# Third and fourth expert layers on chosen rows alone, and a rotation by head groups

**Profiler page.** The page is one execution under the profiler, slowest core; times in us unless marked ns, Lnnn a source line. Parts: engine busy times, 40 slices in busy tenths (PEclk is TensorE's granted clock), DMA queues, the critical chain, the costliest instruction groups (busy, mean ns, idle before and its releaser), DMA issues.

```text
span 2526.3 us, 35845 instructions
## 1 busy us (share of the span) xinstructions
PE 2212.2 (88%) x12067; PEld 1367.0 (54%) x12067; DVE 1495.6 (59%) x3289; ACT 1357.2 (54%) x2008; POOL 36.3 (1%) x43
## 2 busy tenths in 40 slices
PE   6999999754999999999259999699949999958997
PEld 2555555443666666665112222499925555547886
DVE  3777777424677767766772221422276666588887
ACT  3555555321555555655249999344335555545674
POOL 0000000041000000000000000000000000000000
PEclk9999999776999999999679999799959999968998
DMA  3000000112000000000000000000000000000000
GB/s 109 1 1 1 1 0 1 75 50 69 5 5 5 0 4 4 4 0 1 9 1 1 1 0 1 18 17 25 15 15 3 3 0 0 1 27 10 25 17 17
DMA packets 24193, 34.20 MB, mean 14 GB/s; under 512 B 4800, under 2 KB 17360, under 8 KB 23696
## 3 DMA queue, kind: packets, MB, share of 16 engines
q1 hardware_dynamic: 22928, 30.38, 3.8%
q0 software_dynamic: 1152, 2.39, 0.3%
HBM read 26.92 MB, written 5.85 MB: 13 GB/s over the span
## 4 chain that ended last, share of the span: by engine, by line
PE 80%; DVE 10%; ACT 4%; issue 3%; DMA 1%; POOL 1%; SPq 0%; DVEq 0%; ACTq 0%; POOLq 0%
PE ot L1078 11%; PE ot L1752 9%; PE s L1054 6%; PE s L1056 5%; PE s L663 5%; PE ot L674 5%; PE mm L1091 4%; PE mm L631 4%; PE ot L2440 4%; PE s L2465 4%; PE s L1742 2%; PE s L1743 2%; PE s L1744 2%; PE mm L1042 2%; PE mm L1044 2%
## 5 line engine op out<-in xcount | busy, mean ns | idle before, releaser
L1168 ACT ACTIVATE probs<-s,zeros 128x1024 f32<-128x1024 f32 (+4 forms) x384 | 347.1, 920 | 311.7 <-PE s L1056 186.7
L1237 DVE TENSOR_TENSOR big_c<-big_c,probs 128x1024 f32<-128x1024 f32 (+4 forms) x288 | 258.1, 896 | 86.6 <-ACT probs L1168 79.6
L1078 PE MATMUL ot<-probs,big_c 128*64 128x512 f32 (+2 forms) x1280 | 302.9, 575 | 0.0
L2518 ACT ACTIVATE probs<-s,zeros 128x1024 f32<-128x1024 f32 x256 | 267.5, 1113 | 60.3 <-PE s L2465 58.6
L1752 PEld LDWEIGHTS ot<-big_c,big_a 128*128 128x128 f32 x2048 | 237.3, 192 | 9.8 <-issue 5.6
L1752 PE MATMUL ot<-big_c,big_a 128*128 128x128 f32 x2048 | 238.9, 275 | 3.6 <-DVE big_a L1800 3.6
L1775 ACT ACTIVATE big_a<-s,big_c 128x512 f32<-128x512 f32 x256 | 176.2, 701 | 112.2 <-PE s L1744 112.0
L1905 DVE SCALAR_TENSOR_TENSOR res<-ot,small,res 128x128 f32<-128x128 f32 x256 | 71.9, 343 | 170.1 <-PE ot L1752 170.1
L663 PE MATMUL s<-q_ch,k_ch 128*128 128x512 f32 (+3 forms) x384 | 155.5, 505 | 0.0
L1054 PE MATMUL s<-a1d_q_rows,a1d_k_high 128*128 128x512 f32 (+3 forms) x384 | 155.1, 404 | 0.0
L768 ACT ACTIVATE probs<-s,zeros,half 128x1024 f32<-128x1024 f32 (+7 forms) x128 | 106.7, 834 | 89.1 <-PE s L663 80.0
(11 more groups left out here) (288 smaller groups left out, 3724.9 us busy)
## 6 DMA issues: line engine op xcount, KB each, us to landing
big_c<-in_f_w SPq DMA_DIRECT2D x16, 514.0 KB, 3.5
f_raw<-in_f_w SPq DMA_DIRECT2D x8, 514.0 KB, 7.7
big_b<-in_a_dup SPq DMA_DIRECT2D x8, 258.0 KB, 2.6
wide_w<-in_a_wqkv SPq DMA_DIRECT2D x1, 1536.0 KB, 7.8
f_rows<-zero_row SPq DMA_DIRECT2D x1, 1320.0 KB, 15.4
f_rows_in<-f_rows SPq DMA_DIRECT2D x4, 330.0 KB, 4.5
nrm_ch<-in_a_rope SPq DMA_DIRECT2D x1, 1024.0 KB, 9.8
f_outs<-zero_row SPq DMA_DIRECT2D x1, 1024.0 KB, 17.4
```

Source lines behind the costliest of these rows:

```text
L1078: ins = nc.tensor.matmul(ot[odd * DK:(odd + 1) * DK, a:z], v[:, b, k, h, :], probs[:, k % RING, a:z], start=(j == 0), stop=(k == last_key( ...
L1168: nc.scalar.activation(probs[:, k % RING, low:T], s[x][:, low:T], ACT.Exp, bias=zeros[:], scale=scale).then_inc(exp_done.sem, 1)
L1237: nc.vector.tensor_tensor(part, part, probs[:, k % RING, low_of(k):T], ALU.add).then_inc(summed.sem, 1)
L2518: nc.scalar.activation(probs[:, (k % 2) * G2 + h, :], s[i % 2][:], ACT.Exp, bias=zeros[:], scale=D2 ** -0.5).then_inc(exp_done.sem, 1)
```

**Starting point.**

| what | value |
|---|---|
| median time | 2525.11 us |
| time of the profiled execution | 2528.09 us |
| its span | 2526.3 us |
| PE busy | 2212.2 us (88%) |
| PE weight loads busy | 1367.0 us (54%) |
| DVE busy | 1495.6 us (59%) |
| ACT busy | 1357.2 us (54%) |
| POOL busy | 36.3 us (1%) |

**Task.**

```python
# sublayer 5
qkv = jnp.einsum('bnc,cd->bnd', x, w_qkv).reshape(B, N, 3, NUM_HEADS, HEAD_DIM)
q, k, v = (qkv[:, :, 0], qkv[:, :, 1], qkv[:, :, 2])
q, k = _rmsnorm(q, q_scale), _rmsnorm(k, k_scale)     # over each head's 8 numbers
q, k = _apply_rope(q, k)                              # x * cos + rot(x) * sin
...
# sublayer 6: every expert on every token, two of eight weights are not zero
logits = jnp.einsum('bsd,ed->bse', tgt, Wr) + br
top_v, top_i = jax.lax.top_k(logits, 2)
top_w = jax.nn.softmax(top_v, axis=-1)
router_w = jnp.sum(jax.nn.one_hot(top_i, n_exp) * top_w[..., None], axis=-2)
h = jax.nn.relu(jnp.einsum('bsd,efd->bsef', tgt, W1) + b1)      # F = 512
o = jnp.einsum('bsef,edf->bsed', h, W2) + b2
tgt2 = jnp.einsum('bsed,bse->bsd', o, router_w)
return _layer_norm(tgt + tgt2, gamma, beta)
...
# sublayer 8: the router is itself a layer of 512; the experts use selu
gate_logits = _ffn(xf, gate_wi, gate_bi, gate_wo, gate_bo)
topv, topi = jax.lax.top_k(gate_logits, K)
topv = topv / jnp.sum(topv, axis=-1, keepdims=True)
h = jax.nn.selu(jnp.einsum('nh,ehf->enf', xf, exp_wi) + exp_bi[:, None, :])
out_e = jnp.einsum('enf,efh->enh', h, exp_wo) + exp_bo[:, None, :]
out = jnp.einsum('enh,ne->nh', out_e, w)
```

**Change tried.** The two expert layers no longer run every expert on every tile. From the top two of each token VectorE works out a slot: per batch, rows are packed by expert into blocks of 128, each expert beginning a new block, 23 blocks per batch (46 in all). GpSimd scatters the rows into DRAM, they are loaded back in four parts per batch, and each block is computed with the weights of its expert, whose number TensorE reads from a table in SBUF. The rows are now the stationary operand of the first layer, so the hidden values are transposed before the second. Results are scattered by GpSimd to DRAM, loaded in token order and mixed. The DRAM lists are cleared at the start, and index tables are made once at the end of the first expert layer. In attention 2 norm and rotation work on four heads at a time, those of the next turn inside the loop, with the gains folded into the tables; the addition of the output bias moves behind the second split.

```diff
+SP_BLOCKS = 2 * T // P + E - 1
...
-        def experts(name, selu, used, at):
+        def sparse_experts(name, selu, choose, weigh, free, gate_over):
...
+            QUARTERS = [(0, 6), (6, 12), (12, 18), (18, SP_BLOCKS)]
+            G, PAIRS = B * SP_BLOCKS, SP_BLOCKS * B // 2
+            LAG = 2 if selu else 1
+            HID = 3
...
             def sync(sp):
-                if n_before:
-                    sp.wait_ge(norm_ready, n_before)
+                sp.wait_ge(*free)
+                for e in range(E):
+                    sp.dma_start(raw[:, e, :], d[name + "_w"][e][:, 0:2 * F]).then_inc(w_loaded.sem, 16)
+                with nc.allow_non_contiguous_dma(reason="four words of each row"):
+                    sp.dma_start(b1_cols[:].rearrange("p (e f) -> p e f", f=FC),
+                                 d[name + "_w"][:, :, 2 * F:2 * F + FC].rearrange("e p f -> p e f")
+                                 ).then_inc(w_loaded.sem, 16)
+                sp.wait_ge(norm_ready, n_before)
                 sp.dma_start(b2, d[name + "_b2"]).then_inc(b_loaded.sem, 16)
+                for h in range(B):
+                    wait_for(sp, sent[h], 16 * 2 * TB)
+                    for q, (a, z) in enumerate(QUARTERS):
+                        sp.dma_start(rows[:, h * SP_BLOCKS + a:h * SP_BLOCKS + z, :],
+                                     rows_in[h][a * P:z * P, :].rearrange("(t p) c -> p t c", p=P)
+                                     ).then_inc(rows_loaded[h][q].sem, 16)
+                for h in range(B):
+                    wait_for(sp, returned[h], 16 * SP_BLOCKS)
+                    for k in range(2):
+                        at = k * B * T + h * T
+                        sp.dma_start(back[h][:, k * TB:(k + 1) * TB, :], outs[at:at + T, :].rearrange(
+                            "(t p) c -> p t c", p=P)).then_inc(back_loaded[h].sem, 16)
...
+                gp.wait_ge(rows_cleared, 16 * 11)
...
+                for h in range(B):
+                    for t in range(TB):
+                        for k in range(2):
+                            gp.indirect_dma_start(
+                                out=rows_in[h], in_=x_row[:, h, k, t, :], in_offset=None,
+                                out_offset=bass.IndirectOffsetOnAxis(ap=slot_u[:, k, h * TB + t:h * TB + t + 1], axis=0)
+                            ).then_inc(sent[h].sem, 16)
+                for g in range(G):
+                    wait_for(gp, y_done, g // 2 + 1)
+                    gp.wait_ge(quarter_of(g).sem, quarter_of(g).here(0, 16))
+                    gp.indirect_dma_start(
+                        out=outs, out_offset=bass.IndirectOffsetOnAxis(ap=rows[:, g, D:D + 1].bitcast(U32), axis=0),
+                        in_=rows[:, g, 0:D], in_offset=None).then_inc(returned[g // SP_BLOCKS].sem, 16)
...
+                def turn_in(p):
+
+                    wait_for(pe, x_split, p - 1)
+                    for g in (2 * p, 2 * p + 1):
+                        pe.wait_ge(quarter_of(g).sem, quarter_of(g).here(0, 16))
+                        ins = nc.tensor.transpose(m(p)[:, g % 2 * P:(g % 2 + 1) * P], rows[:, g, 0:D], ident)
+                    ins.then_inc(x_turned.sem, 1)
+
+                def first_layer(g, e):
+
+                    wait_for(pe, x_split, g // 2 + 1)
+                    wait_for(pe, hid_raised, g - 1)
+                    of_block = slice(g % 2 * P, (g % 2 + 1) * P)
+                    high, low = w_high[:, bass.ds(e * F, F)], w_low[:, bass.ds(e * (2 * F), F)]
+                    nc.tensor.matmul(bank_of(g), x_high[:, g // 2 % 2, of_block], high, start=True, stop=False)
+                    nc.tensor.matmul(bank_of(g), x_low[:, g // 2 % 2, of_block], high, start=False, stop=False)
+                    nc.tensor.matmul(bank_of(g), x_high[:, g // 2 % 2, of_block], low, start=False, stop=False)
+                    nc.tensor.matmul(bank_of(g), picks[:, g, :].broadcast_to((P, P)), b1_rows[:], start=False, stop=True
+                                     ).then_inc(hid_ready.sem, 1)
+
+                def turn_hidden(g):
+
+                    wait_for(pe, hid_done, g + 1)
+                    wait_for(pe, hid_copied, g - 1)
+                    for f in range(FC):
+                        ins = nc.tensor.transpose(turned_bank(g)[:, f * P:(f + 1) * P], hid[:, g % HID, f * P:(f + 1) * P],
+                                                  ident)
+                    ins.then_inc(hid_turned.sem, 1)
+
+                def second_layer(g, e):
+
+                    wait_for(pe, hid_copied, g + 1)
+                    wait_for(pe, y_done, g // 2 - 1)
+                    for f in range(FC):
+                        ins = nc.tensor.matmul(ot[:, g // 2 % 2 * CH + g % 2 * P:g // 2 % 2 * CH + (g % 2 + 1) * P],
+                                               hid_t[:, g % 2, f, :],
+                                               raw[:].rearrange("p e n -> p (e n)")[:, bass.ds(e * (2 * F) + (F + f * D), D)],
+                                               start=(f == 0), stop=(f == FC - 1))
+                    ins.then_inc(y_ready.sem, 1)
+
+                wait_for(pe, picked, 1)
+                wait_for(pe, w_split, 1)
+                turn_in(0)
+                experts_of = {}
+                for g in range(G + LAG + 1):
+                    if g % 2 == 0 and g // 2 + 1 < PAIRS:
+                        turn_in(g // 2 + 1)
+                    if g < G:
+                        experts_of[g] = pe.value_load(block_expert[0:1, g:g + 1], min_val=0, max_val=E - 1)
+                        first_layer(g, experts_of[g])
+                    if 0 <= g - LAG < G:
+                        turn_hidden(g - LAG)
+                    if 0 <= g - LAG - 1 < G:
+                        second_layer(g - LAG - 1, experts_of[g - LAG - 1])
...
+                def combine(h):
+
+                    wait_for(dve, back_loaded[h], 32)
+                    for k in range(2):
+                        for t in range(TB):
+                            tile = h * TB + t
+                            ins = nc.vector.scalar_tensor_tensor(res[:, tile, :], back[h][:, k * TB + t, :],
+                                                                 col[:, 2 + k, tile, :], res[:, tile, :], ALU.mult, ALU.add)
+                        dve_step.done(dve, ins)
+
+                split_in(0)
+                for g in range(G + LAG):
+                    if g % 2 == 0 and g // 2 + 1 < PAIRS:
+                        split_in(g // 2 + 1)
+                    if g < G and selu:
+                        lower(g)
+                    if g - LAG >= 0:
+                        copy_hidden(g - LAG)
+                    if g == G - 5:
+                        combine(0)
+                combine(1)
...
+            sparse_experts("f3", True, choose, weigh, (norm_ready, count["norm"]), gate_over)
             norm(res, x_tok)
...
-            def rope(dve, b):
-
-                tiles = slice(b * TB, (b + 1) * TB)
-                dve.wait_ge(p_copied, (b + 1) * TB)
-                raw = qkv[:, tiles, 0:QK]
-                dve_step.done(dve, nc.vector.tensor_tensor(first_s, raw, raw, ALU.mult))
-                of_heads = first_s.rearrange("p t (h c) -> p t h c", c=D2)
-                ms = mean_sq[b].rearrange("p (t h) -> p t h", t=TB)
-                dve_step.done(dve, nc.vector.tensor_reduce(ms, of_heads, AX.X, ALU.add))
-                inverse_root(dve, roots[b], mean_sq[b], guess[b], 1.0 / D2, RMS_EPS)
-                heads_b = raw.rearrange("p t (h c) -> p t h c", c=D2)
-                dve_step.done(dve, nc.vector.tensor_tensor(
-                    first_s.rearrange("p t (h c) -> p t h c", c=D2), heads_b,
-                    roots[b].rearrange("p (t h) -> p t h", t=TB).unsqueeze(3).broadcast_to((P, TB, 2 * H2, D2)), ALU.mult))
...
+            def scale_heads(dve, turn, b):
+
+                for x in range(2):
+                    raw = raw_of(turn, b, x)
+                    ins = nc.vector.tensor_tensor(first_s[:, x], raw, raw, ALU.mult)
+                dve_step.done(dve, ins)
+                dve_step.done(dve, nc.vector.tensor_reduce(mean_sq, first_s.rearrange("p x t h c -> p (x t h) c"), AX.X,
+                                                           ALU.add))
+                inverse_root(dve, roots, mean_sq, guess, 1.0 / D2, RMS_EPS)
+                of_heads = roots.rearrange("p (x t h) -> p x t h", x=2, t=TB)
+                for x in range(2):
+                    ins = nc.vector.tensor_tensor(first_s[:, x], raw_of(turn, b, x),
+                                                  of_heads[:, x].unsqueeze(3).broadcast_to((P, TB, G2, D2)), ALU.mult)
+                dve_step.done(dve, ins)
+
+            def rotate_heads(dve, turn, b):
+
                 hc = D2 // 2
-                shape = (P, TB, 2 * H2, hc)
-                nc.vector.tensor_tensor(turned_s[:, :, :, 0:hc], of_heads[:, :, :, hc:D2],
```

(154 more changed lines are left out.)

317 lines of the change are left out of this document (241 added, 76 removed).

**Predicted.** TensorE was taken to bound the expert stages. About 16 us less in layer 3, 27 in layer 4 and 26 from the rotation, with 4 us for lists, were put at 65 to 75 us saved: 2450 us, range 2400 to 2515.

**After the run.** New time over old: 0.9593, so faster.

The changed kernel took 2421.47 us, the median of 4 runs (2420.51 to 2424.81), against 2525.57 us for the kernel before in the same measurement. The ratio is 0.9593, with a 95% interval of 0.9576 to 0.961: 104 us less. The profiled execution of the changed kernel has a span of 2422.8 us, 103.5 us under the 2526.3 us of before.

What follows compares the result with a forecast made beforehand.

Steps and rivals of the forecast that it cites:

- the price of a block: Expert layers 3 and 4: about 2.35 us of TensorE a block, 3.0 us with register load and waits; 138 us for 46 blocks.
- the half clock: Expert layers 3 and 4: TensorE, idle during the serial stretch, then starts at half clock, some 10 us more.
- The serial stretch in front: Before the expert blocks: about 9 us for slots, 16 scatters taking 20 us, first rows back 6.7 us after the last starts.
- The tail: Behind the last block: return scatter, 4.6 us load and mixing add 14 us; 8 us of bias products move out.
- The two layers: Expert layers as a whole: about 16 us less in layer 3 and 27 us less in layer 4.
- The rotation: Attention 2: a quarter comes first, the rest under a loop; about 13 us saved in front and 13 at the second half.
- The lists: The new lists, made once, cost 4 us.
- The other side: Register load blocks TensorE each block, clock stays half: 4.6 us a block, stages grow about 40 us, 2585 us; slower 0.10.

**Why the prediction was right, and where it was off.**

Forecast were 2450 us, with 2400 to 2515 as range; measured were 2421.47 us, 104 us under before where some 75 were forecast. The direction and the list of costs were right. Two sizes were too large, the price of a block and the half clock, and the sum was not carried out as it was set down.

- **Main cause.** The two expert layers were bound by TensorE, and they now compute 46 blocks of 128 rows in place of 128. From the first product to the last, layer 3 took 203.1 us before and 112.2 us after, with TensorE busy 110.52 of them, and layer 4 210.6 us before and 137.4 us after: 164 us less in both. Some 83 us of that come back as the stretch in front of the blocks and the longer tail. Without one of a block's products the pace in layer 3 fell from 2.37 to 2.13 us a block, that product's own time, which shows TensorE's work as the limit there. This held as forecast. The layers as a whole are 45.3 and 34.5 us shorter; the rotation in attention 2 gives nearly all of the rest, 24.5 us.
- **The price of a block, the term that was mis-sized.** The forecast put TensorE's own work at 2.35 us a block and then charged 3.0 us, for the register load and the waits between four engines. Layer 3 ran at 2.37 us: the surcharge was nothing there. Layer 4 ran at 2.83 us. With its two VectorE operations of selu left out it ran at 2.37 us too, and with the expert's number known beforehand at 2.64 us. The load is exposed for 0.24 to 0.43 us once in two blocks where TensorE has just waited for VectorE, and not at all where it has not. 46 blocks at 0.63 us too much are 29 us in layer 3, and at 0.17 us too much 8 us in layer 4.
- **The half clock behind the idle stretch.** 10 us were set aside in each layer. In layer 4 the products of 512 columns started 0.43 us apart from 2256.04 us on and 0.23 us apart from 2258.6 us on; the granted clock was 0.57 from 2250 to 2260 us and 1.00 (2.4 GHz, where half is 1.2 GHz) from 2260 us on. TensorE worked at it for 4.9 us from its first transpose at 2253.67. Half of that, 2 to 3 us, is an estimate of what it cost. In layer 3 the blocks ran at 0.98 on average. So this term was some 7 us too large in each layer. What the forecast did not have is a second such stretch in layer 4: VectorE mixed batch 0 for 4.40 us between two blocks, TensorE waited 3.4 us for it, and the clock was 0.72 between 2380 and 2386 us.
- **The serial stretch in front.** Forecast were 9 us for the slots, 20 us of scatters and 6.7 us until the rows are back. Measured in layer 3 were 5.8 us for the slots, 23.9 us of scatters, and 8.6 us from the start of the last scatter to the first product. That such a stretch would be paid in full was right: 16 scatters more made layer 4 20.7 us longer. It takes 36.8 of the 90.9 us that layer 3's products give.
- **The tail.** Forecast were 14 us behind the last block with 8 us of bias products gone, 6 us more; measured were 15.7 against 9.4 us in layer 3, 6.3 more.
- **The two layers, and some luck.** Layer 3 was forecast 16 us shorter and is 45.3 us shorter, layer 4 was forecast 27 us shorter and is 34.5 us shorter. The forecast's own terms do not give these figures: 138 us of blocks, 35.7 us in front, 10 us of half clock and 6 us of tail, against 201 and 212 us, make 11 us less in layer 3 and 22 us less in layer 4. With 26 us for the rotation and 4 us for the lists they make 56 us, so about 2469 us. The forecast said 65 to 75 us and took 75. That it lies nearer to the measured time than its terms do is luck.
- **The rotation.** Forecast were 26 us, in halves at the front and at the second batch. The kernel with the rotation alone took 26 us less than before by the medians, and attention 2 with its norm 24.5 us less in the changed kernel. TensorE's two waits for the split heads fell from 20.5 to 6.8 us at the front and from 10.4 us to nothing at the second batch. The rotations under the loop cost nothing that shows: the copies that end the turns follow each other after 36.2 us before and after (1442.55 to 1478.79 us, then 1419.23 to 1455.45 us). TensorE is busy 243.24 of 250 us there, ScalarE 230.76 and VectorE 88.44.
- **The lists.** 4 us were forecast for the new tables at the end of the first expert layer. The next statistics come at 595.19 us against 592.90. But they come at 589.78 us in the kernel with the rotation alone, whose code is that of before up to there, so the 2.3 us are within what changes between runs. This term stays unmeasured.
- **The other side.** The slower case needed the load to block TensorE in every block and the gaps to hold its clock at half. The waits of 0.35 us in layer 4 left the clock at 1.00, and a block cost 2.83 us there and not 4.6.

**What to carry to other kernels.**

Where a dense form is bound by TensorE, the gain of computing fewer rows is the difference in TensorE's own work. Price a block by that work alone where the other engines need less than it per block (2.35 us estimated, 2.37 measured in layer 3). Add a surcharge only where a round between engines makes TensorE wait (0.46 us a block in layer 4, gone without the two operations of selu). Then subtract in full the chain from the choice to the first rows, one scatter behind the other (36.8 and 33.9 us here), and the way back (6 us). The load of the expert's number into TensorE's registers cost nothing in the layer where TensorE did not wait, and about 0.2 us a block in the one where it did. Carry out the sum of a forecast before its total is taken: here the terms and the total were some 20 us apart.

**What the hardware showed that was not expected.**

- VectorE's work made GpSimd's scatters longer. The 46 return scatters of layer 4 took 1130 ns each on average, those of layer 3 957 ns. With the two VectorE operations of selu left out, layer 4's took 957 ns too. In front of the blocks the second to fifth scatters of each new expert layer took 2.02, 1.19, 2.73 and 1.90 us, the others of the first batch 0.95 to 0.98 us, about 4 us more for the 16 than at the steady pace. In the run with sixteen scatters more the same four numbers stood at the same places of the longer row. They lie beside VectorE's copy of `x` and its split of the weights, as the timeline of layer 3 shows:

```profile
1613.39 1.21 DVE L2244 COPY res<-x_tok 128x2048 f32<-128x2048 f32 x1
1613.42 2.02 POOL L2033 DMA_INDIRECT f_rows<-f_x_row,f_slot_u  x1 [0.30 <-issue]
...
1616.85 4.49 DVE L2259 TENSOR_TENSOR f_w_low<-f_w_raw,f_w_high 128x2048 fp32r<-128x2048 f32 x2
1617.24 2.73 POOL L2033 DMA_INDIRECT f_rows<-f_x_row,f_slot_u  x1 [0.30 <-issue]
```

That these operations lengthen the first scatters too is argued from the times; no run moved them.
- TensorE's clock fell behind some waits and not behind others. Behind a wait of 1.56 us in layer 3 the granted clock was 1.00 (1748 to 1756 us). Behind one of 1.98 us at the same place, in the kernel without the bias product, it was 0.65 for 4.9 us, and behind the 3.4 us in layer 4 it was 0.72 for 6 us.
- A scatter's time on GpSimd is not the time until its rows have landed: the last return scatter of layer 3 starts at 1759.03 us and ends on GpSimd 0.97 us later, at 1760.00, and its data are through at 1761.26. The Trainium skill ("Perfetto Trace Analysis", section "DMA Instruction — SWDGE (GPSIMD)") says that the time reported there ends when the descriptors are written and not when the data have moved; the trace agrees, with 1.3 us between the two.
- The written bytes rise from 5.85 to 22.47 MB. The scatters' queue moves 10.4 MB of that (12.76 against 2.39 MB), and the clearing of the new lists at the start 6 MB (four times 1518 KB). The DMA engines are 0.9 busy in the first fortieth of the span (0.3 before), and TensorE loses nothing by it: it is busy 43.21 of the first 65 us, 43.29 before.
